# Text's quantised product as steps of the quantised attention's pipeline, and scales by two TensorE transposes

## The chip, the cores and the metric

The kernel runs on one core of one Trainium2 chip. The metric is the device time of one execution in microseconds (us). Three runs of the kernel before gave 1706.78, 1703.28 and 1702.84, a median of 1703.28.

## The reference, cut to what matters

The program is a two-layer decoder over 8192 tokens of 128 features (128 sequences of 64). It has six sublayers; the change touches the fifth, a "BitNet" cross attention. Each linear layer in it quantises its whole input with one scale:

```python
def bitnet_linear(x, W, b):
    w_scale = max(mean(|W|), 1e-5)
    qW = sign(W) * (|W| > 0.5 * w_scale)
    i_scale = max(max(|x|), 1e-8) / 127.0           # one number for the whole tensor
    qx = clip(round(x / i_scale), -128, 127)
    return einsum('...i,oi->...o', qx, qW) * (w_scale * i_scale) + b

vis          = bitnet_linear(dinov2_features, W_d2v, b_d2v)
image_embeds = bitnet_linear(vis, W_img, b_img)
fused        = bitnet_linear(text_embeddings, W_txt, b_txt)
for Wa, ba in ((W_att0, b_att0), (W_att1, b_att1)):
    kv = bitnet_linear(image_embeds, Wa, ba)
    k  = concatenate([kv, kv], axis=-1)
    attn  = softmax(einsum('bse,bpe->bsp', fused, k) / sqrt(128))
    fused = fused + 0.1 * einsum('bsp,bpe->bse', attn, k)
h = relu(bitnet_linear(concatenate([fused, mean of image_embeds]), W_f1, b_f1))
return bitnet_linear(h, W_f2, b_f2)
```

The scale needs the largest magnitude over all tokens and features. So a tensor must be whole before its quantising can begin, and features lie on partitions, so the last step of that maximum goes across partitions.

## The kernel before, in words

Tokens are worked in 16 groups of 512 (`NG = 16`). In this sublayer activations stand transposed: 128 features on partitions, tokens along the free axis, in the SBUF arrays G1, G2 and G3 of 128 x 8192. The order of work is written out by hand: a sublayer is a chain of blocks, inside a block each engine runs its own list of instructions in order with explicit semaphore waits, and at the end of a block the engines meet. `next_phase` adds a clearing of semaphores and a barrier.

`input_scale` (L837) makes one scale. VectorE reduces 17 partial maxima to one number a partition (L843), GpSimd takes the maximum over the 128 partitions (`partition_all_reduce`, L855), and VectorE makes from it `isc` (L845), `inv` and `osc`, the factors for quantising and for scaling the product back, and clears `stat`. It is called six times: ctx, vis, img, text, cat, hid. GpSimd makes one more reduction over partitions, a sum for the weights (L834), ahead of all these; the change leaves it. Between the calls text and cat GpSimd runs ordinary adds (L1082), and after hid it normalises for the last sublayer (L1555).

The text's part before is four serial pieces after its scale. `quantise` (L858) has ScalarE scale and round 1024 tokens at a time (L867) and VectorE convert to bf16 (L882). `bit_linear` (L886) multiplies by the ternary weights in 16 matmuls (L895), ScalarE scales out (L904) and VectorE takes partial maxima (L913), which are not used for the text. A small block restores `osc` and clears `stat` (L1124 to L1125). Then `next_phase` and `bit_attention` (L919) follow.

`bit_attention` runs two layers of 16 units as one software pipeline of 38 steps. Unit u works at step s = u + lag. Each engine's list for step s is:

- TensorE: scores of unit s-1 (L970), keys of unit s (L952, and L958 for the second layout), transposes of the probabilities of s-3 (L978), the weighted sum of s-4 (L991). Ahead of step 0 it runs 20 matmuls whose result isn't used (L1002).
- ScalarE: copy of the keys of unit s (L1011), exponentials of s-1 (L1016), copy of the transposed probabilities of s-3 (L1021).
- VectorE: update of `fused` for s-5 (L1062), copy of the second key layout of s (L1036), maximum and subtraction for s-1 (L1044, L1046), sum, reciprocal and division for s-2 (L1052, L1054, L1056). After the last step come 16 maxima over `fused` (L1075).
- GpSimd: 16 adds of a bias to x (L1082), which nothing in the pipeline waits for.

`bit_ffn` (L1177) quantises `fused` with 512-token pieces of the same two instructions (L1213 on ScalarE, L1220 on VectorE) and multiplies (L1196).

Of the kernel before, what the change touches and what calls it, by code (L numbers as in the profile page):

```python
# [833 lines left out]
            pool.partition_all_reduce(sb["wall"][:], sb["wsum"][:], P, bass.bass_isa.ReduceOp.add).then_inc(s_all, 1)  # L834


def input_scale(nc, sb, sem, tag, weight, parts=P, extra=None):  # L837

    s_max, s_all, s_a, s_b = (sem(n + tag) for n in ("max_", "allmax_", "iscale_", "inv_"))
    with nc.Block() as block:  # L840
        @block.vector
        def _(dve):
            dve.tensor_reduce(out=sb["amax"][:], in_=sb["stat"][:], axis=AX.X, op=ALU.max).then_inc(s_max, 1)  # L843
            dve.wait_ge(s_all, 1)
            dve.tensor_scalar(sb["isc"][:], sb["amaxall"][:], 1e-8, 1.0 / 127.0, ALU.max, ALU.mult).then_inc(s_a, 1)  # L845
            dve.wait_ge(s_a, 1)
            dve.reciprocal(sb["inv"][:], sb["isc"][:])
            dve.tensor_scalar(sb["osc"][:], sb["wscale"][:], sb["isc"][:, 0:1], None, ALU.mult).then_inc(s_b, 1)
            dve.wait_ge(s_b, 1)
            dve.memset(sb["stat"][:], 0.0)  # L850

        @block.gpsimd
        def _(pool):
            pool.wait_ge(s_max, 1)
            pool.partition_all_reduce(sb["amaxall"][:], sb["amax"][:], P, bass.bass_isa.ReduceOp.max).then_inc(s_all, 1)  # L855


def quantise(nc, sb, sem, tag, src, dst, parts=P):  # L858
# [60 lines left out]
def bit_attention(nc, sb, ps, sem, qimg):  # L919
# [4 lines left out]
        "kT", "kT_ready", "k", "k_ready", "s", "s_max", "s_shift", "s_exp"))  # L924
    s_su, s_rc, s_p, s_pt, s_ptc, s_o, s_u, s_ab = (S(n) for n in (
        "s_sum", "s_rec", "p", "pT", "pT_ready", "o", "updated", "absmax"))
    fused = sb["G3"]
    kT, kk, st, pT, mx, sm = (sb[n] for n in ("b_kT", "b_k", "b_s", "b_pT", "b_mx", "b_sm"))
    KT, KK, SS, PT, OO = ps[0], ps[1], ps[2:4], ps[6:8], ps[4:6]
    scale = DIM ** -0.5  # L930
    full = sb["ident"][:].bitcast(BF16)
    N, LAST = 2 * NG, 6
    name = lambda u: f"att{u // NG}"
    tokens = lambda u: slice(512 * (u % NG), 512 * (u % NG) + 512)
    osc = lambda u: sb["osc"][:, WS[name(u)]:WS[name(u)] + 1]

    def steps(program):
        for s in range(N + LAST):
            program(s)

    def at(s, lag):
        return s - lag if 0 <= s - lag < N else None

    def tiles(ap):
        return ap.rearrange("p (j n) -> p j n", j=4)

    with nc.Block() as block:
        @block.tensor
        def _(pe):
            def keys(u):  # L950
                after(pe, s_ktc, u)
                pe.matmul(KT[:, :], lhsT=sb["t_" + name(u)][:], rhs=qimg[:, tokens(u)], start=True, stop=True).then_inc(s_kt, 1)  # L952
                after(pe, s_kkc, u)
                for j in range(4):
                    for b in range(2):
                        n = 512 * (u % NG) + P * j + SEQ * b
                        at = SEQ * (2 * (j // 2) + b)
                        mm = pe.matmul(KK[64 * (j % 2):64 * (j % 2) + 64, at:at + SEQ], lhsT=qimg[:, n:n + SEQ],  # L958
                                       rhs=sb["t_" + name(u)][:, 0:64], start=True, stop=True)
                mm.then_inc(s_kk, 1)  # L960

            def scores(u):
                pe.wait_ge(s_ktc, u + 1)
                after(pe, s_u, u - NG + 1)
                after(pe, s_sh, u - 1)
                for j in range(4):
                    for b in range(2):
                        n = P * j + SEQ * b
                        f = 512 * (u % NG) + n
                        mm = pe.matmul(SS[u % 2][SEQ * b:SEQ * b + SEQ, SEQ * j:SEQ * j + SEQ], lhsT=fused[:, f:f + SEQ],  # L970
                                       rhs=kT[:, u % 2, n:n + SEQ], start=True, stop=True)
                mm.then_inc(s_s, 1)

            def turn(u):
                pe.wait_ge(s_p, u + 1)
                after(pe, s_ptc, u - 1)
                for i in range(2):
                    mm = pe.transpose(PT[u % 2][:, P * i:P * i + P], st[:, u % 4, P * i:P * i + P], sb["ident"][:])  # L978
                mm.then_inc(s_pt, 1)

            def mix(u):
                pe.wait_ge(s_ptc, u + 1)
                pe.wait_ge(s_kkc, u + 1)
# [20 lines left out]
            steps(program)  # L1004

        @block.scalar
        def _(act):
            def copy_kT(u):
                act.wait_ge(s_kt, u + 1)
                after(act, s_s, u - 1)  # L1010
                act.activation(kT[:, u % 2, :], KT[:, :], ACT.Identity, bias=sb["bb_" + name(u)][:, 0:1],  # L1011
                               scale=osc(u)).then_inc(s_ktc, 1)

            def exps(u):
                act.wait_ge(s_sh, u + 1)
                act.activation(st[:, u % 4, :], st[:, u % 4, :], ACT.Exp, scale=scale).then_inc(s_e, 1)  # L1016

            def copy_pT(u):
                act.wait_ge(s_pt, u + 1)
                after(act, s_o, u - 1)  # L1020
                act.activation(pT[:, u % 2, :], PT[u % 2][:, 0:2 * P], ACT.Copy).then_inc(s_ptc, 1)  # L1021

            def program(s):
                for lag, do in ((0, copy_kT), (1, exps), (3, copy_pT)):
                    u = at(s, lag)
                    if u is not None:
                        do(u)

            steps(program)

        @block.vector
        def _(dve):
            def copy_k(u):
                dve.wait_ge(s_kk, u + 1)
                after(dve, s_o, u - 5)
# [49 lines left out]
def bitnet(nc, sb, ps, sem, next_phase):  # L1085
# [12 lines left out]
    input_scale(nc, sb, sem, "ctx", "d2v")  # L1098
    quantise(nc, sb, sem, "ctx", ctxT, qa, CTX)
    bit_linear(nc, sb, ps, sem, "vis", "d2v", "bb_d2v", qa, sb["G3"], CTX)  # L1100
    input_scale(nc, sb, sem, "vis", "img")
    quantise(nc, sb, sem, "vis", sb["G3"], qb)
    bit_linear(nc, sb, ps, sem, "img", "img", "bb_img", qb, sb["G1"])
    input_scale(nc, sb, sem, "img", "att0")


    s_av = sem("averaged")
# [69 lines left out]
def bit_ffn(nc, sb, ps, sem, fused, qx):  # L1177
# [408 lines left out]
def decoder_kernel(nc, d, out, scratch):  # L1586

    with ExitStack() as ctx:
# [310 lines left out]
```

## Time and profile before

| | |
|---|---|
| median of the runs | 1703.28 us |
| profiled execution | 1700.38 us, span 1698.6 us |
| TensorE matmul busy | 1397.3 us (82%) |
| VectorE busy | 1245.6 us (73%) |
| ScalarE busy | 807.5 us (48%) |
| GpSimd busy | 425.6 us (25%) |
| text's quantising to the start of the attention's phase | 1178.0 to 1201.4 us of the span |
| attention's phase, to the last maximum | 1202.6 to 1318.2 us |

PE stands for TensorE's matmuls, PEld for its weight loads, DVE for VectorE, ACT for ScalarE and POOL for GpSimd. A row of the timeline gives start in us, duration in us, engine, line, operation, output and inputs, and in brackets how long the engine had been idle and which event ended that. Consecutive instructions of one line are merged, with their count behind an x. A busy share of the whole span is a mean over stages that have different limits, so the rows below are read stage by stage. A row of the windows gives a stretch of the span and its length, the busy us of PE, PEld, DVE, ACT and POOL with instruction counts, PEclk (the granted TensorE clock, 1.00 is 2.4 GHz and 0.50 is 1.2 GHz), the DMA share and GB/s.

### The profile page before, as it was taken

The page shows a single profiled execution, that of the slowest core. Times are in us where ns is not written, and L with a number is a line of the kernel's source. Part 1 is how long each engine was busy: PE and PEld are TensorE (multiplying, and loading weights), DVE is VectorE, ACT ScalarE, POOL GpSimd, SP SyncE. Part 2 cuts the span into 40 slices and gives each one's busy share as a digit, 9 for nine tenths or more (in the row PEclk, how much of TensorE's full clock was granted, in tenths as well). Part 3 has the DMA queues.
Part 4 walks back from the last instruction along what each step waited for, and adds up shares of the span by engine and source line. Part 5 has one row for each costly group of instructions (what it writes and reads, how often), then busy time and mean ns, then how long its engine had stood idle before and what let it go on. Part 6 is the DMA issues. An engine that isn't in the chain of part 4 may idle for free. (4 is left out here: it accounts for less than half of the span.)

```text
span 1698.6 us, 45515 instructions
## 1 busy us (share of the span) xinstructions
PE 1397.3 (82%) x18504; PEld 919.3 (54%) x18544; DVE 1245.6 (73%) x2573; ACT 807.5 (48%) x1212; POOL 425.6 (25%) x493
## 2 busy tenths in 40 slices
PE   4999998599999879969999996224675466899998
PEld 2677776277777623336777775002354134556666
DVE  4788887388888767746777776778799778465655
ACT  1567675255555357724444442464543246333331
POOL 2255554422221097232222310000400000412200
PEclk9999998799999979989999998555798579899999
DMA  5113110001001000000001010000000000234343
GB/s 229 20 19 75 39 22 8 6 17 20 19 19 20 9 0 1 1 2 17 18 16 19 15 19 3 1 0 0 2 3 2 0 1 1 52 79 100 84 108 89
DMA packets 25274, 49.00 MB, mean 29 GB/s; under 512 B 7280, under 2 KB 8304, under 8 KB 24432
## 3 DMA queue, kind: packets, MB, share of 16 engines
q1 hardware_dynamic: 25072, 46.14, 11.1%
q8 instruction: 148, 2.42, 0.6%
q14 instruction: 54, 0.44, 0.1%
HBM read 29.59 MB, written 4.72 MB: 20 GB/s over the span
## 5 line engine op out<-in xcount | busy, mean ns | idle before, releaser
L392 DVE TENSOR_REDUCE sb_ring<-banks 128x16 f32<-128x1024 f32 x192 | 234.6, 1222 | 108.0 <-PE banks L186 55.2
L323 ACT ACTIVATE sb_ring<-banks 128x1024 f32<-128x1024 f32 x192 | 196.5, 1024 | 192.2 <-PE banks L200 192.1
L395 DVE TENSOR_TENSOR sb_ring<-banks,sb_ring 128x1024 f32<-128x1024 f32 x192 | 235.1, 1224 | 6.6
L216 PE MATMUL banks<-sb_ring 128*64 128x18 f32 x6144 | 216.4, 214 | 3.4 <-DVE sb_ring L406 3.3
L216 PEld LDWEIGHTS banks<-sb_ring 128*64 128x64 f32 x6144 | 198.1, 140 | 33.4 <-issue 33.4
L200 PE MATMUL banks<-sb_pack_first,sb_ring 128*128 128x128 f32 x1536 | 208.5, 279 | 0.7 <-DVE sb_ring L395 0.7
L200 PEld LDWEIGHTS banks<-sb_pack_first,sb_ring 128*128 128x128 f32 x1536 | 169.1, 142 | 50.6 <-issue 48.8
L505 POOL TENSOR_SCALAR sb_ring<-sb_x,sb_mean,sb_rstd 128x128 f32<-128x128 f32 x120 | 93.5, 793 | 322.6 <-PE banks L150 322.6
L186 PE MATMUL banks<-sb_G,sb_ring 32*64 32x256 f32 x3072 | 132.6, 401 | 11.9 <-DVE sb_ring L395 11.5
L712 ACT ACTIVATE sb_G<-banks,sb_pack_rest 128x512 f32<-128x512 f32 x128 | 88.6, 780 | 44.2 <-PE banks L667 42.6
L1456 ACT ACTIVATE sb_ring<-banks 128x512 f32<-128x512 f32 x80 | 47.8, 597 | 127.9 <-PE banks L1405 127.9
L1520 DVE TENSOR_TENSOR sb_G<-banks,sb_ring 128x512 f32<-128x512 f32 x80 | 55.2, 691 | 58.7 <-PE banks L1406 32.8
L186 PEld LDWEIGHTS banks<-sb_G,sb_ring 32*64 32x64 f32 x3072 | 45.0, 130 | 92.3 <-DVE sb_ring L395 47.0
L1555 POOL TENSOR_SCALAR sb_ring<-sb_x,sb_mean,sb_rstd 128x128 f32<-128x128 f32 x56 | 45.4, 822 | 185.2 <-PE banks L1382 107.6
L1405 PE MATMUL banks<-sb_G,sb_pack_rest 128*128 128x512 f32 x160 | 84.9, 613 | 1.0 <-DVE sb_G L1520 1.0
L1406 PE MATMUL banks<-sb_G,sb_pack_rest 128*128 128x512 f32 x160 | 83.2, 602 | 0.0
L775 POOL TENSOR_SCALAR sb_ring<-sb_x,sb_mean,sb_rstd 128x128 f32<-128x128 f32 x64 | 62.3, 984 | 70.8 <-SPq L643 58.9
L317 ACT ACTIVATE sb_ring<-banks 64x512 f32<-64x512 f32 x96 | 60.8, 633 | 37.3 <-PE banks L169 36.6
L143 PE MATMUL banks<-sb_pack_first 128*128 128x512 bf16 x156 | 43.5, 433 | 40.0 <-PEq L66 40.0
L1413 PE MATMUL banks<-sb_pack_rest,sb_G 128*128 128x128 f32 x640 | 74.2, 275 | 2.6 <-DVE sb_G L1513 2.6
L1413 PEld LDWEIGHTS banks<-sb_pack_rest,sb_G 128*128 128x128 f32 x640 | 73.0, 192 | 4.7 <-DVE sb_G L1513 2.8
L415 DVE TENSOR_TENSOR sb_x<-banks,sb_x 128x128 f32<-128x128 f32 x128 | 37.3, 292 | 48.3 <-ACT sb_ring L328 36.1
(233 smaller groups left out, 2621.9 us busy)
## 6 DMA issues: line engine op xcount, KB each, us to landing
sb_G<-scratch_comb SPq DMA_DIRECT2D x64, 256.0 KB, 6.5
sb_G<-sb_ring SPq DMA_DIRECT2D x720, 16.0 KB
sb_x<-in_x SPq DMA_DIRECT2D x8, 512.0 KB, 7.1
out_x<-sb_x SPq DMA_DIRECT2D x8, 512.0 KB, 8.3
sb_G<-in_ctxT SPq DMA_DIRECT2D x4, 768.0 KB, 5.4
sb_G<-in_pack_early SPq DMA_DIRECT2D x1, 2688.0 KB, 16.0
sb_pack_rest<-in_pack_rest SPq DMA_DIRECT2D x1, 2399.5 KB, 21.1
scratch_comb<-sb_ring SPq DMA_DIRECT2D x8, 64.0 KB
```

The costliest lines, as they stand in the source:

```text
L186: mm = pe.matmul(ps[r][64 * b:64 * b + 64, 0:256], lhsT=qT[h, g % 2, n:n + 64], rhs=km[h, g % 2, :, n:n + 64], start=True, stop=not causal)
L200: mm = pe.transpose(ps[4 + c // 4][:, P * (c % 4):P * (c % 4) + P], sx[:, t % 2, P * c:P * c + P], sb["ident"][:])
L216: mm = pe.matmul(OB[h, 2 * VW * c:2 * VW * c + 2 * VW], lhsT=pt[:, t % 2, P * c + 64 * b:P * c + 64 * b + 64], rhs=vb[:, g % 2, j, b, c, : ...
L323: act.activation(pt[:, t % 2, :].rearrange("p (g n) -> p g n", g=2), sb["banks"][:, 4:6, :], ACT.Exp).then_inc(s_exp, 1)
L392: dve.tensor_reduce(out=nmx[:, t % 2, :].rearrange("p (g h) -> p g h", g=4), in_=scores, axis=AX.X, op=ALU.max).then_inc(s_max, 1)
L395: dve.tensor_tensor(heads(sx[:, t % 2, :]), scores, nmx[:, t % 2, :].rearrange("p (g h) -> p g h", g=4) .unsqueeze(3).to_broadcast([P, 4, ...
L505: ins = pool.tensor_scalar(xn[:, j, :], x[:, t, :], sb["mean"][:, t:t + 1], sb["rstd"][:, t:t + 1], ALU.subtract, ALU.mult)
L712: act.activation(hid[:, g % 2, c, :], EB[c % 4][:, :], ACT.Relu, bias=sb["b_1"][:, c:c + 1], scale=sb["w_1"][:, c:c + 1]).then_inc(s_hid, 1)
L775: ins = pool.tensor_scalar(xn[:, g % 2, j, :], x[:, t, :], sb["mean"][:, t:t + 1], sb["rstd"][:, t:t + 1], ALU.subtract, ALU.mult)
L1405: pe.matmul(ps[a][:, :], lhsT=sb["w_gate"][:, c, :], rhs=hT[:, tokens(g)], start=True, stop=True).then_inc(s_gate, 1)
L1406: pe.matmul(ps[a + 1][:, :], lhsT=sb["w_up"][:, c, :], rhs=hT[:, tokens(g)], start=True, stop=True).then_inc(s_up, 1)
L1413: mm = pe.matmul(DB[g % 2][:, P * j:P * j + P], lhsT=hid[:, g % 2, c, P * j:P * j + P], rhs=sb["w_down"][:, c, :], start=(c == 0), stop=(c ...
```

## The change

`quantise`, `bit_linear` and the small block of the text go. Their work becomes new steps of the attention's pipeline, which now starts at step -2 (`FIRST`), in 512-token groups. With g = s + 2, ScalarE rounds group g at the end of step s and VectorE converts it at the end of step s. TensorE multiplies group s + 1 at the start of step s, and ScalarE scales it out to `fused` at the start of step s. The product has one PSUM bank (`TX`); for that the transposed probabilities give up one of their two (`PT`). The keys' factors are read from `osc_img`. In `input_scale` TensorE turns the column of maxima to a row, VectorE reduces the row and spreads it, and TensorE turns it back to a column.

```diff
-def input_scale(nc, sb, sem, tag, weight, parts=P, extra=None):
+def input_scale(nc, sb, ps, sem, tag):
+    ROW, COL = ps[7][0:1, 0:P], ps[6][:, 0:1]
+        @block.tensor
+        def _(pe):
+            pe.wait_ge(s_max, 1)
+            pe.transpose(ROW, sb["amax"][:], sb["ident"][:]).then_inc(s_row, 1)
+            pe.wait_ge(s_spread, 1)
+            pe.transpose(COL, sb["amax_row"][0:1, :], sb["ident"][0:1, 0:1]).then_inc(s_col, 1)
...
             dve.tensor_reduce(out=sb["amax"][:], in_=sb["stat"][:], axis=AX.X, op=ALU.max).then_inc(s_max, 1)
-            dve.wait_ge(s_all, 1)
-            dve.tensor_scalar(sb["isc"][:], sb["amaxall"][:], 1e-8, 1.0 / 127.0, ALU.max, ALU.mult).then_inc(s_a, 1)
+            dve.wait_ge(s_row, 1)
+            dve.tensor_reduce(out=sb["amaxall"][0:1, :], in_=ROW, axis=AX.X, op=ALU.max).then_inc(s_one, 1)
+            dve.wait_ge(s_one, 1)
+            dve.tensor_copy(sb["amax_row"][0:1, :], sb["amaxall"][0:1, 0:1].to_broadcast([1, P])).then_inc(s_spread, 1)
+            dve.wait_ge(s_col, 1)
+            dve.tensor_scalar(sb["isc"][:], COL, 1e-8, 1.0 / 127.0, ALU.max, ALU.mult).then_inc(s_a, 1)
...
-            pool.partition_all_reduce(sb["amaxall"][:], sb["amax"][:], P, bass.bass_isa.ReduceOp.max).then_inc(s_all, 1)

 bit_attention:
-    KT, KK, SS, PT, OO = ps[0], ps[1], ps[2:4], ps[6:8], ps[4:6]
+    KT, KK, SS, OO, PT, TX = ps[0], ps[1], ps[2:4], ps[4:6], ps[6], ps[7]
-    N, LAST = 2 * NG, 6
+    N, LAST, FIRST = 2 * NG, 6, -2
+    def text(s, lag):
+        return s - FIRST - lag if 0 <= s - FIRST - lag < NG else None
 TensorE:
             def scores(u):
                 pe.wait_ge(s_ktc, u + 1)
+                if u < NG:
+                    pe.wait_ge(s_te, u + 1)
+            def fuse(g):
+                pe.wait_ge(s_tq, g + 1)
+                after(pe, s_te, g)
+                pe.matmul(TX[:, :], lhsT=sb["t_txt"][:], rhs=qt[:, g % 2, :], start=True, stop=True).then_inc(s_tp, 1)
             def turn(u):
                 pe.wait_ge(s_p, u + 1)
-                after(pe, s_ptc, u - 1)
+                after(pe, s_ptc, u)
             def program(s):
+                g = text(s, 1)
+                if g is not None:
+                    fuse(g)
                 for lag, do in ((1, scores), (0, keys), (3, turn), (4, mix)):
 ScalarE:
+            def round_text(g):
+                after(act, s_tq, g - 1)
+                act.activation(rnd[:, g % 2, :], fused[:, tokens(g)], ACT.Identity, bias=sb["roundc"][:, 0:1],
+                               scale=sb["inv"][:, 0:1]).then_inc(s_tr, 1)
+            def move_text(g):
+                act.wait_ge(s_tp, g + 1)
+                act.activation(fused[:, tokens(g)], TX[:, :], ACT.Identity, bias=sb["bb_txt"][:, 0:1],
+                               scale=sb["osc"][:, w:w + 1]).then_inc(s_te, 1)
             def program(s):
+                g = text(s, 1)
+                if g is not None:
+                    move_text(g)
                 for lag, do in ((0, copy_kT), (1, exps), (3, copy_pT)):
...
+                g = text(s, 0)
+                if g is not None:
+                    round_text(g)
 VectorE:
+            def quantise_text(g):
+                dve.wait_ge(s_tr, g + 1)
+                after(dve, s_tp, g - 1)
+                dve.tensor_scalar(qt[:, g % 2, :], rnd[:, g % 2, :], ROUND, 127.0, ALU.subtract, ALU.min).then_inc(s_tq, 1)
             def program(s):
                 for lag, do in ((5, update), (0, copy_k), (1, shift), (2, divide)):
...
+                g = text(s, 0)
+                if g is not None:
+                    quantise_text(g)

 bitnet:
-    input_scale(nc, sb, sem, "text", "txt")
-    quantise(nc, sb, sem, "text", sb["G3"], qb)
-    bit_linear(nc, sb, ps, sem, "txt", "txt", "bb_txt", qb, sb["G3"])
-            dve.tensor_copy(sb["osc"][:], sb["osc_img"][:])
-            dve.memset(sb["stat"][:], 0.0)
+    input_scale(nc, sb, ps, sem, "text")
     next_phase()
     bit_attention(nc, sb, ps, sem, qa)
```

## Rows read from the trace of the kernel before

**Rows 1.** Page, part 5: GpSimd's normalising for the last sublayer; busy, mean ns, idle.

```profile
L1555 POOL TENSOR_SCALAR sb_ring<-sb_x,sb_mean,sb_rstd 128x128 f32<-128x128 f32 x56 | 45.4, 822 | 185.2 <-PE banks L1382 107.6 <-issue 77.7
```

**Rows 2.** Windows: before the text's scale, in the pipeline's start, in its middle.

```profile
1160.00:1168.00 8.00, 5.56 (x22) 3.57 (x21) 8.00 (x26) 2.99 (x5) 0.00 (x0) 0.50 0.00 0
...
1216.00:1224.00 8.00, 6.00 (x134) 4.84 (x136) 7.53 (x19) 3.18 (x8) 8.00 (x8) 0.79 0.01 2
...
1227.00:1254.00 27.00, 19.54 (x547) 15.52 (x556) 26.00 (x77) 13.54 (x30) 0.39 (x1) 1.00 0.01 3
```

**Rows 3.** Timeline: from the text's scale to the first copy of keys.

```profile
1177.97 0.07 DVE L850 MEMSET sb_stat<- 128x17 f32 x1
...
1201.36 0.07 DVE L1125 MEMSET sb_stat<- 128x17 f32 x1
...
1202.59 6.42 PE L1002 MATMUL banks<-sb_pack_first 128*128 128x512 bf16 x20 [4.41 <-PEq L1605]
...
1209.52 0.48 DVE L1036 SCALAR_TENSOR_TENSOR sb_ring<-banks,sb_osc,sb_pack_rest 128x256 f32<-128x256 f32 x1 [8.09 <-PE banks L958]
1209.86 17.53 POOL L1082 TENSOR_TENSOR sb_x<-sb_x,sb_pack_rest 128x512 f32<-128x512 f32 x16 [32.47 <-issue]
```

**Rows 4.** Timeline: one step in the pipeline's middle, by its leading rows.

```profile
1248.73 0.47 DVE L1036 SCALAR_TENSOR_TENSOR sb_ring<-banks,sb_osc,sb_pack_rest 128x256 f32<-128x256 f32 x1
...
1249.59 0.69 PE L970 MATMUL banks<-sb_ring,sb_G 128*64 128x64 f32 x16
...
1250.03 0.42 ACT L1016 ACTIVATE sb_ring<-sb_ring 128x256 f32<-128x256 f32 x1 [1.46 <-DVE sb_ring L1046]
...
1250.35 0.37 ACT L1021 ACTIVATE sb_ring<-banks 128x256 f32<-128x256 f32 x1
...
1250.52 0.32 PE L958 MATMUL banks<-sb_t_att,sb_G 128*64 128x64 bf16 x8 [0.25 <-issue]
1250.57 0.42 DVE L1056 TENSOR_TENSOR sb_ring<-sb_ring 128x256 f32<-128x256 f32 x1
1250.63 0.78 ACT L1011 ACTIVATE sb_ring<-banks,sb_pack_rest,sb_osc 128x512 f32<-128x512 f32 x1
```

**Rows 5.** One line's instructions, L1036: count, ns min/median/max, first and last start.

```profile
L1036 DVE SCALAR_TENSOR_TENSOR sb_ring<-banks,sb_osc,sb_pack_rest x32: 470/474/484, 1209.5 to 1297.1; 128x256 f32<-128x256 f32 x32
```

**Rows 6.** Timeline: first quantising of bit_ffn, and later two 512-column matmuls in a row.

```profile
1327.02 2.93 ACT L1213 ACTIVATE sb_ring<-sb_G,sb_roundc,sb_inv 128x512 f32<-128x512 f32 x4 [22.25 <-PEq L1605]
...
1327.86 0.43 DVE L1220 TENSOR_SCALAR sb_G<-sb_ring 128x512 bf16<-128x512 f32 x1 [0.20 <-ACT sb_ring L1213]
1328.34 0.13 PEld L1196 LDWEIGHTS banks<-sb_G,sb_t_f 128*128 128x128 bf16 x2 [20.62 <-DVE sb_G L1220]
...
1380.81 0.38 PE L1270 MATMUL banks<-sb_G,sb_t_f 128*128 128x512 bf16 x1
...
1381.03 0.38 PE L1271 MATMUL banks<-sb_qavg,sb_t_f 128*128 128x512 bf16 x1
```

**Rows 7.** Timeline: scores and keys in the pipeline's start, at the lower clock.

```profile
1216.89 1.12 PE L970 MATMUL banks<-sb_ring,sb_G 128*64 128x64 f32 x16
...
1218.49 0.43 PE L958 MATMUL banks<-sb_t_att,sb_G 128*64 128x64 bf16 x8 [0.47 <-issue]
```

**Rows 8.** Timeline: VectorE beside GpSimd; then one line's instructions, L743, beside GpSimd.

```profile
1215.12 1.33 DVE L1056 TENSOR_TENSOR sb_ring<-sb_ring 128x256 f32<-128x256 f32 x1
...
L743 DVE CAST sb_G<-sb_G x16: 426/558/1414, 609.9 to 719.8; 128x512 bf16<-128x512 f32 x16
```

**Rows 9.** Timeline: the maximum over partitions for text, then for cat.

```profile
1177.42 0.15 DVE L845 TENSOR_SCALAR sb_isc<-sb_amaxall 128x1 f32<-128x1 f32 x1 [0.48 <-POOL sb_amaxall L855]
...
1318.52 0.29 DVE L1131 TENSOR_REDUCE sb_stat<-sb_avg 128x1 f32<-128x128 f32 x1 [0.31 <-PEq L947]
...
1325.58 0.15 DVE L845 TENSOR_SCALAR sb_isc<-sb_amaxall 128x1 f32<-128x1 f32 x1 [6.30 <-POOL sb_amaxall L855]
```

**Rows 10.** One line's instructions, L1163: fp32 transposes of 128 columns.

```profile
L1163 PE MATMUL banks<-sb_pack_first,sb_ring x64: 417/421/477, 1150.5 to 1174.6; 128*128 128x128 f32 x64
```

More of the change, by code:

```diff
@@ L834, in _ @@
             pool.partition_all_reduce(sb["wall"][:], sb["wsum"][:], P, bass.bass_isa.ReduceOp.add).then_inc(s_all, 1)
-def input_scale(nc, sb, sem, tag, weight, parts=P, extra=None):
-    s_max, s_all, s_a, s_b = (sem(n + tag) for n in ("max_", "allmax_", "iscale_", "inv_"))
+def input_scale(nc, sb, ps, sem, tag):
+    s_max, s_row, s_one, s_spread, s_col, s_a, s_b = (sem(n + tag) for n in (
+        "max_", "row_", "rowmax_", "spread_", "column_", "iscale_", "inv_"))
+    ROW, COL = ps[7][0:1, 0:P], ps[6][:, 0:1]
     with nc.Block() as block:
+        @block.tensor
[4 more added lines that the diff above has]
+            pe.transpose(COL, sb["amax_row"][0:1, :], sb["ident"][0:1, 0:1]).then_inc(s_col, 1)
         @block.vector
@@ L843, in _ @@
             dve.tensor_reduce(out=sb["amax"][:], in_=sb["stat"][:], axis=AX.X, op=ALU.max).then_inc(s_max, 1)
-            dve.wait_ge(s_all, 1)
-            dve.tensor_scalar(sb["isc"][:], sb["amaxall"][:], 1e-8, 1.0 / 127.0, ALU.max, ALU.mult).then_inc(s_a, 1)
+            dve.wait_ge(s_row, 1)
[4 more added lines that the diff above has]
+            dve.tensor_scalar(sb["isc"][:], COL, 1e-8, 1.0 / 127.0, ALU.max, ALU.mult).then_inc(s_a, 1)
             dve.wait_ge(s_a, 1)
             dve.reciprocal(sb["inv"][:], sb["isc"][:])
-            dve.tensor_scalar(sb["osc"][:], sb["wscale"][:], sb["isc"][:, 0:1], None, ALU.mult).then_inc(s_b, 1)
-            dve.wait_ge(s_b, 1)
+            dve.tensor_scalar(sb["osc"][:], sb["wscale"][:], sb["isc"][:, 0:1], None, ALU.mult)
             dve.memset(sb["stat"][:], 0.0)
-        @block.gpsimd
-        def _(pool):
-            pool.wait_ge(s_max, 1)
-            pool.partition_all_reduce(sb["amaxall"][:], sb["amax"][:], P, bass.bass_isa.ReduceOp.max).then_inc(s_all, 1)
 def quantise(nc, sb, sem, tag, src, dst, parts=P):
@@ L926, in bit_attention @@
         "s_sum", "s_rec", "p", "pT", "pT_ready", "o", "updated", "absmax"))
+    s_tr, s_tq, s_tp, s_te = S("t_rounded"), S("t_quantised"), S("t_product"), S("t_ready")
     fused = sb["G3"]
+    rnd, qt = sb["b_rnd"], sb["b_qt"]
     kT, kk, st, pT, mx, sm = (sb[n] for n in ("b_kT", "b_k", "b_s", "b_pT", "b_mx", "b_sm"))
-    KT, KK, SS, PT, OO = ps[0], ps[1], ps[2:4], ps[6:8], ps[4:6]
+    KT, KK, SS, OO, PT, TX = ps[0], ps[1], ps[2:4], ps[4:6], ps[6], ps[7]
     scale = DIM ** -0.5
     full = sb["ident"][:].bitcast(BF16)
-    N, LAST = 2 * NG, 6
+    N, LAST, FIRST = 2 * NG, 6, -2
     name = lambda u: f"att{u // NG}"
     tokens = lambda u: slice(512 * (u % NG), 512 * (u % NG) + 512)
-    osc = lambda u: sb["osc"][:, WS[name(u)]:WS[name(u)] + 1]
+    osc = lambda u: sb["osc_img"][:, WS[name(u)]:WS[name(u)] + 1]
     def steps(program):
-        for s in range(N + LAST):
+        for s in range(FIRST, N + LAST):
             program(s)
@@ L972, in scores @@
                 mm.then_inc(s_s, 1)
+            def fuse(g):
+                pe.wait_ge(s_tq, g + 1)
+                after(pe, s_te, g)
+                pe.matmul(TX[:, :], lhsT=sb["t_txt"][:], rhs=qt[:, g % 2, :], start=True, stop=True).then_inc(s_tp, 1)
             def turn(u):
                 pe.wait_ge(s_p, u + 1)
-                after(pe, s_ptc, u - 1)
+                after(pe, s_ptc, u)
                 for i in range(2):
-                    mm = pe.transpose(PT[u % 2][:, P * i:P * i + P], st[:, u % 4, P * i:P * i + P], sb["ident"][:])
+                    mm = pe.transpose(PT[:, P * i:P * i + P], st[:, u % 4, P * i:P * i + P], sb["ident"][:])
                 mm.then_inc(s_pt, 1)
@@ L1007, in _ @@
         def _(act):
+            def round_text(g):
[3 more added lines that the diff above has]
+            def move_text(g):
+                w = WS["txt"]
+                act.wait_ge(s_tp, g + 1)
+                act.activation(fused[:, tokens(g)], TX[:, :], ACT.Identity, bias=sb["bb_txt"][:, 0:1],
+                               scale=sb["osc"][:, w:w + 1]).then_inc(s_te, 1)
             def copy_kT(u):
@@ L1020, in copy_pT @@
                 after(act, s_o, u - 1)
-                act.activation(pT[:, u % 2, :], PT[u % 2][:, 0:2 * P], ACT.Copy).then_inc(s_ptc, 1)
+                act.activation(pT[:, u % 2, :], PT[:, 0:2 * P], ACT.Copy).then_inc(s_ptc, 1)
             def program(s):
+                g = text(s, 1)
+                if g is not None:
+                    move_text(g)
                 for lag, do in ((0, copy_kT), (1, exps), (3, copy_pT)):
@@ L1097, in _ @@
                               apply_absolute_value=True)
-    input_scale(nc, sb, sem, "ctx", "d2v")
+    input_scale(nc, sb, ps, sem, "ctx")
     quantise(nc, sb, sem, "ctx", ctxT, qa, CTX)
     bit_linear(nc, sb, ps, sem, "vis", "d2v", "bb_d2v", qa, sb["G3"], CTX)
-    input_scale(nc, sb, sem, "vis", "img")
+    input_scale(nc, sb, ps, sem, "vis")
     quantise(nc, sb, sem, "vis", sb["G3"], qb)
     bit_linear(nc, sb, ps, sem, "img", "img", "bb_img", qb, sb["G1"])
-    input_scale(nc, sb, sem, "img", "att0")
+    input_scale(nc, sb, ps, sem, "img")
     s_av = sem("averaged")
@@ L1117, in bitnet @@
     turn_x(nc, sb, ps, sem, "text")
-    input_scale(nc, sb, sem, "text", "txt")
-    quantise(nc, sb, sem, "text", sb["G3"], qb)
-    bit_linear(nc, sb, ps, sem, "txt", "txt", "bb_txt", qb, sb["G3"])
-    with nc.Block() as block:
-        @block.vector
-        def _(dve):
-            dve.tensor_copy(sb["osc"][:], sb["osc_img"][:])
-            dve.memset(sb["stat"][:], 0.0)
+    input_scale(nc, sb, ps, sem, "text")
     next_phase()
@@ L1131, in _ @@
             dve.tensor_reduce(out=sb["stat"][:, NG:NG + 1], in_=sb["avg"][:], axis=AX.X, op=ALU.max, apply_absolute_value=True)
-    input_scale(nc, sb, sem, "cat", "f1")
+    input_scale(nc, sb, ps, sem, "cat")
     next_phase()
@@ L1246, in _ @@
             dve.tensor_tensor(sb["stat"][:, 0:NC], sb["hmax"][:], sb["bb_f1"][:], ALU.add)
-    input_scale(nc, sb, sem, "hid", "f2")
+    input_scale(nc, sb, ps, sem, "hid")
     s_c = sem("f2_offset")
@@ L1705, in decoder_kernel @@
         part("b_pT", 2, 256)
+        part("b_rnd", 2, 512)
+        sb["b_qt"] = ring[:, at[0]:at[0] + 512].bitcast(BF16).rearrange("p (r n) -> p r n", r=2)
+        at[0] += 512
         part("b_mx", 2, 4)
@@ L1722, in decoder_kernel @@
         for name, width in (("wsum", 7), ("wall", 7), ("wscale", 7), ("wthr", 7), ("wnthr", 7), ("osc", 7),
-                            ("osc_img", 7), ("roundc", 1), ("stat", 17), ("amax", 1), ("amaxall", 1), ("isc", 1),
+                            ("osc_img", 7), ("roundc", 1), ("stat", 17), ("amax", 1), ("amaxall", 1), ("isc", 1), ("amax_row", P),
                             ("inv", 1), ("avg", BATCH), ("hmax", 4)):
```

## The prediction

> **What bounds the kernel now.** I read the page first, then windows over the stages, then the timeline of the stages that the change touches. The page's shares (TensorE 82%, VectorE 73%) are means over unlike stages. The windows show the difference: in the middle of the quantised attention's pipeline TensorE is busy 19.5 of 27 us and VectorE 26.0 of 27 [rows 2]. VectorE sets the pace there, and TensorE has slack. The text's part ahead of it is serial: from the clear that ends the text's scale (1178.04) to the clear that ends its small block (1201.43) nothing of the attention runs, and the phase starts 1.16 us later with 20 idle matmuls of 6.42 us [rows 3].
>
> I call K(s) the start of VectorE's copy of the keys of unit s, the first thing in its step that needs TensorE's work of that step. K(0) is 1209.52 [rows 3], the last one, K(31), is 1297.1 [rows 5], and the one at 1248.73 [rows 4] is K(14): VectorE has 8 instructions a step, 77 of them in 27 us are 9.6 steps or about 2.8 us each [rows 2], so 48.4 us are 17 steps of 2.845.
>
> **The front: what is gained.** Before, the way from the end of the text's scale to K(0) is 1209.52 - 1178.04 = 31.5 us [rows 3]. After, counted from the same point: 1.16 to the phase's first matmul and 6.42 for the idle matmuls make 7.6. Group 0 is rounded and converted under them. Its product takes 0.38 [rows 6], ScalarE's scaling out 0.78 (the keys' copy of the same shape [rows 4]), which ends at 8.8. Only then can ScalarE round group 1: 0.84 from its start to VectorE's start, 0.43 for the conversion, 0.05 to TensorE [rows 6]. That is 10.1. The product of group 1 holds TensorE for 0.22 (start to start of two such matmuls [rows 6]), the keys for 0.56 (1.25 less the scores' 0.69 [rows 4]), and with a hand-over of 0.05 K(0) is at 10.95. Gain: 31.5 - 10.95 = 20.5 us.
>
> **The pipeline: what is lost.** Here I follow the order of the lists, since each engine works its own in order. TensorE begins step s with the product of group s + 1. That waits for VectorE's conversion of the group, which is the very last instruction of VectorE's step s - 1. Behind the waiting product stand the scores of s - 1 and the keys of s, and VectorE's step s cannot pass its copy of keys without them. Before, TensorE ran scores and keys while VectorE was still dividing: the keys were done at 1250.84 while the division began at 1250.57 and ended at 1250.99 [rows 4]. This cover goes. Moreover, the conversion waits for ScalarE's rounding, which is the last of ScalarE's step, behind the exponentials, which wait for this step's subtraction. So one loop goes through all of a step:
>
> - from K to the exponentials 1.30, to the copy of the probabilities 0.32, to the next instruction of ScalarE 0.28 [rows 4];
> - rounding to conversion 0.84, conversion 0.43, to TensorE 0.05, product 0.22 [rows 6];
> - scores and keys 1.25 (1249.59 to 1250.84 [rows 4]), to VectorE 0.05.
>
> The sum is 4.74 us a step in place of 2.845. VectorE is then late no more through its own work but through TensorE: its update (two instructions) hides in the wait. The first step has no exponentials: the keys' copy ends about 0.5 after K(0), and with 0.84 + 0.43 + 0.05 + 0.22 + 1.25 + 0.05 it lasts 3.4. The product of group 15 is in step 14, so K(0) to K(14) become 3.4 + 13 x 4.74 = 65.0 us, against 1248.73 - 1209.52 = 39.2 [rows 3, 4]: a loss of 25.8. From K(14) on, nothing of the text is left and the pace is the old one. The one bank of transposed probabilities costs nothing: the copy that it waits for is a step old. At the upper clock the pipeline and its front together lose 25.8 - 20.5 = 5.3 us.
>
> **TensorE's clock** is now in that loop. At the lower level scores and keys took 1216.89 to 1218.92, 2.03 in place of 1.25 [rows 7], and the product would take about 0.43 in place of 0.22: 0.99 a step, 13.9 over 14, and 0.5 in the front. Which level will it be? TensorE does 19.54 / 27 x 2.845 = 2.06 us of work a step, with the product 2.4, of 4.74: half busy, with a stretch of some 2 us idle. At 72% the clock stood at 1.00, in the pipeline's start with its gaps it fell to 0.79 over 8 us, and with 5.56 of 8 us busy at the lower level it didn't rise [rows 2]. I take half of the loss, 7.0; both ends, 0 and 14.4, stay for the range. By the Trainium skill ("TensorE: Matmul & The Clock Gate", the section on the second HAM failure mode) short idle spells between groups of matmuls let the clock swing between its two levels; that would give the middle case, where either single level gives an end.
>
> **GpSimd beside VectorE.** Its 17.5 us of adds start 7.3 us into the phase as before [rows 3], now over K(0) to K(3). Beside it a division took 1.33 in place of 0.42 [rows 4, 8]. The division has 0.5 of slack in the new loop, the conversion none. A conversion of this shape in another stage beside GpSimd took 0.43 to 1.41, median 0.56 [rows 8]. Some five conversions: 0.7 to 5.0 us; nearest to the median with one or two bad ones, 1.5.
>
> **The six scales.** VectorE's wait for GpSimd was 0.48 for text, and 6.30 for cat [rows 9]; I read the other four calls as like text's. GpSimd had done other work just ahead of cat, so I take the 5.8 as its change of program, which goes with the instruction. The new chain: two transposes of at most 0.42 each at the lower clock [rows 10], a reduction of 128 columns 0.29 [rows 9], a copy to a row between 0.07 (a clear [rows 3]) and 0.29, say 0.20, and five hand-overs of 0.05 to 0.06: 1.6 us. Five calls lose 1.1 each, cat gains 4.7: +0.8. Bounds: with transposes of 0.22 and the cheapest copy a chain of 1.0, -2.7 in all; with a chain twice as long, 3.2, +10.5. That GpSimd also starts its normalising for the last sublayer earlier gains nothing: it has 185 us idle ahead of that line's instructions, 107.6 of it waiting for TensorE [rows 1].
>
> The skill speaks against this edit ("GPSIMD Engine Reference", section "Key points"): partition-axis reductions are what GpSimd is to be used for. By it all six chains would be dearer than the call. For five I agree from the rows; at cat the trace has 6.30.
>
> **The sum**, against the profiled execution's 1700.38 (span 1698.6): 25.8 - 20.5 + 7.0 + 1.5 + 0.8 = +14.6, or 1715.0. The median of the runs is 2.9 above the profiled one, so 1718.
>
> **Rivals.**
> - *The loop at one clock level.* Upper throughout: 5.3 + 1.5 + 0.8 = +7.6, 1711. For it speaks the 1.00 at 72% work; against it the fall to 0.79 in the start [rows 2]. Lower throughout: + 14.4, 1725.
> - *The pipeline hides the text* (faster). If the engines' lists slip past each other so that VectorE stays the only bound, the price is its own 16 x 0.43 = 6.9, and the time -20.5 + 6.9 + 1.5 + 0.8 = -11.3, 1692. VectorE has so little idle and TensorE and ScalarE so much that shares alone say this. It decides if the product of group s + 1 finds its conversion a step old. The lists say it does not: even is reached where 3.4 + 13 steps are 39.2 + 18.2, at a step of 4.15 us, and 4.74 is worked out.
> - *GpSimd's delay at cat isn't the call's* (the change doesn't do what it says): the 5.8 stays as something else at that boundary, +20.4, 1724.
> - *The new chain is at its long end*, 3.2 us: 9.7 more, 1728. This is also the result by the rule for reductions.
>
> **Chances.** Forecast 0.45 (alone 1713 to 1723), upper clock 0.22, lower clock 0.15, hidden 0.10, cat 0.04, long chain 0.04. A difference under 0.3% (5 us) can't be told from none; the upper clock case with cheap transposes and little contention reaches into that. So faster 0.12, same 0.10, slower 0.78. The range goes from 1704 (upper clock, cheap scales) to 1731 (lower clock with half the worst of the rest).
>
> **What would show it.** In the changed kernel's timeline K to K should be near 4.7 to 5.7 over the first 14 steps, then 2.85; the matmul of the text should start right behind the conversion, and the copy of the keys right behind the keys. VectorE should be some 70% busy there and idle for TensorE. K(0) should come 11 us after the text's scale. POOL should be gone from the scales, with about 1.6 us from the maximum to `isc` in all six, cat too. I am wrong if K to K is under 4.15 early on, or if the clock stays at one level; a scale chain above 2 us would spoil that term.

## The result

The changed kernel took 1721.41 us (median of 4 runs, 1717.91 to 1728.55) against 1704.2 us for the kernel before (1702.84 to 1706.78). The ratio is 1.011, with a 95% interval of 1.0079 to 1.014. It is slower by 17.2 us, where 14.6 were forecast.

The profiled execution of the changed kernel took 1717.91 us, its span is 1716.1. The windows (columns as in [rows 2]) show the pipeline with text, then, in the last row, without.

```profile
1200.00:1210.00 10.00, 4.96 (x53) 3.17 (x54) 4.17 (x9) 4.45 (x7) 6.45 (x6) 0.50 0.00 0
1210.00:1220.00 10.00, 5.31 (x75) 3.48 (x75) 5.59 (x16) 5.06 (x10) 0.00 (x0) 0.50 0.01 2
1220.00:1230.00 10.00, 6.15 (x109) 4.43 (x109) 5.43 (x16) 5.37 (x10) 0.00 (x0) 0.58 0.00 1
1230.00:1240.00 10.00, 6.85 (x118) 4.90 (x120) 6.25 (x18) 5.20 (x10) 0.00 (x0) 0.59 0.01 2
1240.00:1250.00 10.00, 6.50 (x118) 4.76 (x120) 5.93 (x17) 5.23 (x9) 0.00 (x0) 0.67 0.01 2
...
1290.00:1310.00 20.00, 14.50 (x407) 11.49 (x414) 19.27 (x58) 9.76 (x22) 0.00 (x0) 1.00 0.01 3
```

VectorE, the bound before with 26.0 of 27 us [rows 2], is busy 42 to 63% in these stretches with text; the prediction had expected some 70%. TensorE's mean granted clock is 0.50 at first, its lower level, and 0.58 to 0.67 later. Without text both are as before. One step with text, from K(4) to K(5), in the timeline of the changed kernel answers [rows 4]; L1080 is the copy of keys, the K of the prediction:

```profile
1215.55 0.48 DVE L1080 SCALAR_TENSOR_TENSOR sb_ring<-banks,sb_osc_img,sb_pack_rest 128x256 f32<-128x256 f32 x1 [2.67 <-PE banks L970]
...
1216.86 0.42 ACT L1049 ACTIVATE sb_ring<-sb_ring 128x256 f32<-128x256 f32 x1 [0.90 <-DVE sb_ring L1090]
1217.18 0.37 ACT L1054 ACTIVATE sb_ring<-banks 128x256 f32<-128x256 f32 x1
...
1217.45 0.80 ACT L1032 ACTIVATE sb_ring<-sb_G,sb_roundc,sb_inv 128x512 f32<-128x512 f32 x1
1218.28 0.43 DVE L1075 TENSOR_SCALAR sb_ring<-sb_ring 128x512 bf16<-128x512 f32 x1 [0.46 <-ACT sb_ring L1032]
...
1218.77 0.61 PE L991 MATMUL banks<-sb_ring,sb_t_txt 128*128 128x512 bf16 x1 [1.58 <-DVE sb_ring L1075]
1219.30 0.94 PEld L984 LDWEIGHTS banks<-sb_ring,sb_G 128*64 128x64 f32 x16 [0.43 <-issue]
...
1220.89 0.43 PE L970 MATMUL banks<-sb_t_att,sb_G 128*64 128x64 bf16 x8 [0.47 <-issue]
...
1221.37 0.48 DVE L1080 SCALAR_TENSOR_TENSOR sb_ring<-banks,sb_osc_img,sb_pack_rest 128x256 f32<-128x256 f32 x1 [2.00 <-PE banks L970]
```

Read it from start to start: exponentials (L1049) 1.31 after K, the copy of probabilities (L1054) 0.32 later, the rounding (L1032) 0.27 later, conversion (L1075) 0.83, product (L991) 0.49, scores (L984) 0.53, the end of the keys (L970) 2.02 after that, the next K 0.05. Each row starts where the one before lets it. This step is at the lower clock, 5.82 us.

The two scales that [rows 9] shows, in the changed kernel: text's, whose 0.17 us of maximum end at 1178.18, then the start and the end of cat's chain.

```profile
1178.01 0.17 DVE L852 TENSOR_REDUCE sb_amax<-sb_stat 128x1 f32<-128x17 f32 x1 [0.32 <-PEq L1181]
...
1178.23 0.37 PE L846 MATMUL banks<-sb_pack_first,sb_amax 128*1 128x128 f32 x1 [1.99 <-DVE sb_amax L852]
1178.64 0.28 DVE L854 TENSOR_REDUCE sb_amaxall<-banks 1x1 f32<-1x128 f32 x1 [0.47 <-PE banks L846]
1178.96 0.21 DVE L856 COPY sb_amax_row<-sb_amaxall 1x128 f32<-1x128 f32 x1
...
1179.23 0.26 PE L848 MATMUL banks<-sb_pack_first,sb_amax_row 1*128 1x1 f32 x1 [0.62 <-DVE sb_amax_row L856]
1179.53 0.16 DVE L858 TENSOR_SCALAR sb_isc<-banks 128x1 f32<-128x1 f32 x1 [0.35 <-PE banks L848]
...
1341.11 0.17 DVE L852 TENSOR_REDUCE sb_amax<-sb_stat 128x1 f32<-128x17 f32 x1 [0.36 <-PEq L1168]
...
1342.63 0.16 DVE L858 TENSOR_SCALAR sb_isc<-banks 128x1 f32<-128x1 f32 x1 [0.35 <-PE banks L848]
```

The chain, from the end of the maximum to `isc`, is 1.35 us at both places, and 1.34 or 1.35 in the other four. Before, it was 6.30 at cat, and 0.48 to 0.51 in the other five.

**How the runs are compared.** The profiled executions differ by some us in stages that no edit touches. So beside the times I use the fifth sublayer alone, from the first VectorE instruction of its layer norm (L69) to that of the next sublayer's. Before, these two starts are

```profile
1053.06 0.27 DVE L69 TENSOR_TENSOR sb_mean<-sb_st 128x64 f32<-128x64 f32 x1 [1.01 <-PEq L1605]
...
1440.67 0.27 DVE L69 TENSOR_TENSOR sb_mean<-sb_st 128x64 f32<-128x64 f32 x1 [0.82 <-PEq L1605]
```

or 387.6 us. In the changed kernel the stretch is 1051.14 to 1458.80, 407.7. The table has all kernels. Sublayer is this stretch in the profiled execution, and the last column is the time between the starts of the keys' copies K(0) and K(14), read from the timeline of each. A ratio is to runs of the kernel before in the same session; their medians were 1704.2, 1704.9, 1704.3 and, for the last ratio, 1701.9. The median of "scales only" counts one of its ten runs that took 1915.18 us at a granted clock of 0.728, in place of 0.90 to 0.91, and its ratio does not.

| kernel | time, us | ratio (95%) | sublayer | K(0) to K(14) |
|---|---|---|---|---|
| before | 1704.2 | | 387.6 | 39.2 |
| changed | 1721.4 | 1.0079 to 1.014 | 407.7 | 77.7 |
| scales only | 1701.1 | 0.9959 to 1.0001 | 387.2 | 39.2 |
| text only | 1722.5 | 1.0081 to 1.0148 | 406.8 | 78.6 |
| rounding early | 1714.3 | 1.0037 to 1.0091 | 397.8 | 70.6 |
| idle matmuls | 1714.5 | 1.0037 to 1.0081 | 398.7 | 71.3 |
| older conversion | 1688.8 | 0.9886 to 0.9949 | 375.8 | 49.6 |
| older conversion, rounding early | 1688.6 | 0.9873 to 0.9931 | 371.1 | 45.1 |
| the same, adds late | 1681.9 | 0.9876 to 0.9912 | 370.6 | 43.3 |
| before, no adds | 1690.7, one run | | 380.4 | 37.3 |
| changed, no adds | 1724.6, one run | | 405.0 | 76.7 |

### The profile page after: what moved, and what is told of

It reads as the page before. It is cut to its first block and busy times, and to the rows that moved or that the text cites. A ratio compares the mean times of both kernels' runs of the same rounds, so it can differ in the third digit from the quotient of the medians.

```text
span 1716.1 us, 45401 instructions
## 1 busy us (share of the span) xinstructions
PE 1408.5 (82%) x18516; PEld 927.2 (54%) x18556; DVE 1239.4 (72%) x2575; ACT 812.8 (47%) x1220; POOL 422.8 (25%) x487
## 5 line engine op out<-in xcount | busy, mean ns | idle before, releaser
L317 ACT ACTIVATE sb_ring<-banks 64x512 f32<-64x512 f32 x96 | 60.8, 634 | 37.3 <-PE banks L169 36.5
L415 DVE TENSOR_TENSOR sb_x<-banks,sb_x 128x128 f32<-128x128 f32 x128 | 37.3, 291 | 48.5 <-ACT sb_ring L328 36.2
```

## The experiments

**The two parts of the change, each alone.** First the new `input_scale` in the kernel before, then the old one in the changed kernel:

```diff
-def input_scale(nc, sb, sem, tag, weight, ...)      # GpSimd's partition_all_reduce
+def input_scale(nc, sb, ps, sem, tag)               # two transposes; the text's part as before
```

> The kernel before with only the new scale chain (two transposes), the text's part as it was. My theory: five calls lose 1.35 - 0.48 = 0.87 us each and cat gains 6.30 - 1.35 = 4.95 us, together -0.6 us, so about 1703.6 us, not to be told from before; in the trace the wait from the maximum to isc is 1.35 us in all six, cat too. Rival (the 5.8 us at cat belong to the boundary and not to the call): cat's wait stays near 6 us, or the time appears at the next wait, and the kernel is +5 us, 1709. The skill's rule for partition reductions (GPSIMD Engine Reference, Key points) would have all six dearer, also 1709 or more.

Measured: 1701.06 us, ratio 0.998 (0.9959 to 1.0001), which can't be told from before; the sublayer is 0.4 us shorter. The wait at cat is gone (maximum ends at 1322.05, `isc` at 1323.39), and nothing else in the sublayer became longer for it. So the 5.8 us were the call's, and the chain takes nearly all of them back: 0.87 at each of the five other calls, and its own 1.35 in place of 0.48 at cat.

> The kernel after with the old scale call on GpSimd, the text still in the pipeline. My theory: the whole loss is the pipeline's, so it stays, +18 us against before plus the 0.6 us that the scales gave: about 1722 us. K to K of the first 14 steps 4.8 or 5.8 us as in the kernel after. Rival (the scales' transposes cause part of the loss, by their chain or by what they do to TensorE's clock): 1712 or less.

Measured: 1722.48 us, sublayer 406.8, K(0) to K(14) 78.6, and the wait at cat is 6.19 again. The whole loss is the pipeline's. The sublayer is 0.9 us shorter than the changed kernel's, where the old scales should have made it 0.6 longer: from text's `isc` to K(0) it took 11.1 us in place of 13.0, a stretch that varied by as much between kernels that do the same work in it.

**The product takes a conversion that is a step old.** Same work, one step more in the pipeline:

```diff
-    N, LAST, FIRST = 2 * NG, 6, -2
+    N, LAST, FIRST = 2 * NG, 6, -3
-                g = text(s, 1)     # TensorE's product, ScalarE's scaling out
+                g = text(s, 2)
```

> The kernel after, with the pipeline begun one step earlier (-3) and the text's product and scaling out two steps behind the conversion in place of one, so that the product of step s finds a conversion that is a step old. The work is the same. Theory of the loop: VectorE is the bound again with its own 0.43 us more, K to K 2.85 + 0.43 = 3.3 us, K(0) to K(14) about 46 us in place of 77.7, so 1721 - 32 = 1689 us, faster than both kernels. Rival (TensorE's lower clock is the cause by itself): the clock stays at the lower level, where a step's TensorE work is 3.7 to 3.9 us, K(0) to K(14) 54 us, 1698 us. Rival (ScalarE's added work of 1.5 us a step is the bound): K to K stays over 4 us, 1706 or more.

Measured: 1688.78 us, ratio 0.9917 (0.9886 to 0.9949), faster than both kernels. That the 1689 came out is in part luck. K(0) to K(14) is 49.6 us where 46 were expected, so 28.2 of the sublayer's 31.9 us were gained there, 1.5 between `isc` and K(0), and the rest in small parts elsewhere. The clock recovers without idle matmuls: its mean is 0.63 early in the pipeline, while GpSimd's adds run, and 1.00 later. In the windows of this kernel:

```profile
1195.00:1205.00 10.00, 6.74 (x83) 4.22 (x85) 7.58 (x17) 8.03 (x14) 10.00 (x10) 0.63 0.00 0
...
1215.00:1225.00 10.00, 5.76 (x157) 4.36 (x163) 8.41 (x24) 7.63 (x14) 0.00 (x0) 1.00 0.01 2
```

The length of the step was a miss: 3.73 us, not 3.3. The timeline of this kernel shows why, with the same pattern in each step:

```profile
1214.44 0.42 ACT L1049 ACTIVATE sb_ring<-sb_ring 128x256 f32<-128x256 f32 x1 [1.00 <-DVE sb_ring L1090]
...
1215.03 0.81 ACT L1032 ACTIVATE sb_ring<-sb_G,sb_roundc,sb_inv 128x512 f32<-128x512 f32 x1
...
1215.86 0.43 DVE L1075 TENSOR_SCALAR sb_ring<-sb_ring 128x512 bf16<-128x512 f32 x1 [0.46 <-ACT sb_ring L1032]
1216.21 0.75 DVE L1106 SCALAR_TENSOR_TENSOR sb_G<-banks,sb_G 128x256 f32<-128x256 f32 x2
```

The copy of keys no longer waits for TensorE, but VectorE still waits 0.46 us for a rounding that ScalarE has queued behind the exponentials of this step. I had left this second, shorter loop out of the expectation.

**The rounding ahead of the exponentials**, first alone in the changed kernel:

```diff
-                for lag, do in ((0, copy_kT), (1, exps), (3, copy_pT)): ...
-                round_text(g)
+                copy_kT(...)
+                round_text(g)
+                for lag, do in ((1, exps), (3, copy_pT)): ...
```

> The kernel after, with ScalarE's rounding moved ahead of the exponentials in its list; nothing else. Theory of the loop: rounding leaves the loop, the conversion then waits only for VectorE's division (ends 2.27 us behind K in place of the conversion's start at 2.75 to 2.8), so 0.5 us less in each of 13 steps, 6 to 7 us, about 1714 us: a part of the loss and no more. Rival (the conversion's place in VectorE's list alone makes the loop, ScalarE has slack): no change, 1721. Rival (ScalarE alone holds it): K to K near 3.3, 1690.

Measured: 1714.26 us. Steps are 4.29 and 5.27 us at the two clock levels in place of 4.83 and 5.82. Now the conversion starts behind the division without a wait, and the wait for TensorE is left. Measured from K, the conversion starts at 2.19 us in place of 2.73:

```profile
1238.27 0.42 DVE L1102 TENSOR_TENSOR sb_ring<-sb_ring 128x256 f32<-128x256 f32 x1
1238.62 0.42 DVE L1077 TENSOR_SCALAR sb_ring<-sb_ring 128x512 bf16<-128x512 f32 x1
...
1239.09 0.39 PE L991 MATMUL banks<-sb_ring,sb_t_txt 128*128 128x512 bf16 x1 [1.72 <-DVE sb_ring L1077]
...
1241.04 0.48 DVE L1082 SCALAR_TENSOR_TENSOR sb_ring<-banks,sb_osc_img,sb_pack_rest 128x256 f32<-128x256 f32 x1 [1.34 <-PE banks L970]
```

**Idle matmuls against the clock's fall**, in the changed kernel:

```diff
             def fuse(g):
+                after(pe, s_te, g)
+                for _ in range(5 if g > 1 else 0):
+                    pe.matmul(TX..., lhsT=full[:, 0:P], rhs=full..., start=True, stop=True)   # 512 columns
                 pe.wait_ge(s_tq, g + 1)
-                after(pe, s_te, g)
```

> The kernel after with five idle 512-column bf16 matmuls into the text's bank ahead of each wait for a conversion, from group 2 on, put into TensorE's idle time; their result is overwritten. Theory (the loop's length depends on the clock, 4.83 us a step at the upper level and 5.82 at the lower, and the gaps let the clock fall): the clock stays near 1.00, K(0) to K(14) is 3.4 to 5 + 13 x 4.83, about 67 in place of 77.7 us, so about 1711 us. Rival (the lower clock comes from something else, or does not matter): 1721 or more, since the idle matmuls at the lower level take 2.1 us and can push the product back.

Measured: 1714.45 us where 1711 were expected; the sublayer is 9.0 us shorter than the changed kernel's, 6.5 of them between K(0) and K(14). The windows of this kernel:

```profile
1200.00:1230.00 30.00, 21.06 (x241) 11.49 (x243) 15.54 (x37) 16.17 (x25) 12.04 (x11) 0.80 0.00 1
1230.00:1270.00 40.00, 29.14 (x554) 17.79 (x562) 26.82 (x74) 24.48 (x42) 0.00 (x0) 1.00 0.01 2
```

From K(4) to K(14) the mean granted clock is 0.98, and these ten steps are 4.83 to 4.91 us. Before that it still fell, and the conversions beside GpSimd were long (1.25, 0.58, 1.10 and 1.31 us), so K(0) to K(14) is 71.3 and not 67. So in this pipeline filling TensorE's gaps keeps the clock up, and the lower clock costs a step the 1 us that was worked out.

**Both orders together**, the older conversion and the early rounding:

> Both single changes together: the text's product two steps behind the conversion (pipeline from step -3) and ScalarE's rounding ahead of the exponentials. In the run with the older conversion K to K was 3.73 us, and each conversion still sat 0.46 us idle for its rounding. Theory: with the rounding early that goes too, K to K is VectorE's own 2.85 + 0.43 = 3.28 us, 14 steps save 6 us: 1682 to 1683 us. Rival (ScalarE, with moved work of some 3.0 us a step, becomes the bound): K to K stays at 3.7, 1689.

Measured: the step is 3.18 us and the sublayer 371.1, 4.6 less than with the older conversion alone, where 6 were expected. From 1216 to 1236 us VectorE is busy 19.4 of 20 us, so it is the bound again. The time does not show the gain: 1688.62 us against 1688.78, with 1682 to 1683 expected. The profiled execution of this kernel reached the sublayer at 1057.97, that of the other at 1053.69, in stages that the edit does not touch. Whether such stages also hid the gain in the other runs, whose times go from 1680.78 to 1691.15, is not shown.

**GpSimd's adds left out** (this part of the sum for x is missing in both kernels), in the kernel before and in the changed one:

```diff
         def _(pool):
-            for g in range(NG): ... pool.tensor_tensor(v, v, sb["bB_f2"]..., ALU.add)
+            pass
```

> The kernel before without GpSimd's 16 adds of a bias to x in the attention's phase (that part of the sum is left out). Theory (the 6.30 us at cat are GpSimd's change of program, because it did other work just ahead of it): the wait at cat is 0.48 us as in the other five calls, and the time is 5.8 us less plus up to 2 us for VectorE undisturbed, 1696 to 1699. Rival (the delay belongs to the boundary or to GpSimd's long idle time): the wait at cat stays near 6.3 us.

Measured: the wait at cat in this kernel is that of every other call,

```profile
1315.30 0.15 DVE L845 TENSOR_SCALAR sb_isc<-sb_amaxall 128x1 f32<-128x1 f32 x1 [0.48 <-POOL sb_amaxall L855]
```

in place of 6.30 [rows 9]. The sublayer is 7.2 us shorter: 5.8 at cat and 2.0 in K(0) to K(14), with 0.6 given back elsewhere. The single time, 1690.7, is below the 1696 expected: 13.5 us less than before, of which the sublayer accounts for 7.2. The rest lies outside the sublayer, where nothing was edited.

> The kernel after without the same adds (left out of the sum). Theory (VectorE's conversions of 0.66 to 0.92 us and the division of 0.90 in the first four steps are GpSimd's doing): all 16 conversions take 0.41 to 0.43 us, K(0) to K(3) is 1 to 1.5 us shorter at the same clock, the whole about 1719 us. Rival (they are long because of the clock or the start): some stay over 0.6 us.

Measured: all 16 conversions take 0.43 us, and K(0) to K(14) is 76.7, 1.0 less. The adds cost the changed kernel 1 us there. The single time of 1724.6 is not lower, where 1719 were expected: the sublayer is 2.6 us shorter, but this execution reached the sublayer 9 us later than the changed kernel's (1060.12 against 1051.14).

**The adds after the text**, on top of both orders:

```diff
         def _(pool):
+            pool.wait_ge(s_te, NG)
             for g in range(NG):
```

> The kernel with the older conversion and the early rounding, with GpSimd's 16 adds to x held back until all text groups are moved out. Theory (the adds lengthen whatever VectorE does in SBUF beside them, and in the steps with text that is two kinds of instructions, the conversion and the division): conversions are all 0.42 us, K(0) to K(14) falls from 45.1 to about 42 us, and some divisions in steps 14 to 20 grow from 0.42 to 0.5 to 1.3 us, 2 us again; the fifth sublayer from its first to the next one's first VectorE instruction takes 370 us in place of 371.1, the whole 1683 to 1688 us. Rival (the adds cost nothing where the pipeline has slack for them): the sublayer gains the whole 3 us, 368.

Measured: 1681.93 us, ratio 0.9894 (0.9876 to 0.9912), the lowest median. All conversions take 0.42 to 0.43 us, K(0) to K(14) is 43.3, and some later divisions grow, with four steps of 3.32 us in place of 2.85:

```profile
1238.45 0.91 DVE L1102 TENSOR_TENSOR sb_ring<-sb_ring 128x256 f32<-128x256 f32 x1
...
1251.75 0.43 DVE L1102 TENSOR_TENSOR sb_ring<-sb_ring 128x256 f32<-128x256 f32 x1
```

K(0) to K(31) is 93.6 us against 93.5 without the edit, so the adds only moved their cost. The sublayer's 370.6 against 371.1 comes from ahead of the text's scale. The time is 6.7 us lower than without the edit, but the kernel before was 2.4 lower too in that session, and the two ratios, 0.9894 and 0.9902, can't be told apart.

## Why the prediction was right, by its steps

- **The loop.** Its mechanism was right, and the experiments part its pieces. Worked out 4.74 us at the upper clock, measured 4.83; the missing 0.09 a step is 1.2 us in all. Taking the wait away (older conversion) gave back 28 us of K(0) to K(14); starting the conversion 0.54 earlier gave back 0.54 to 0.55 a step. The first step was mis-sized: 3.4 us forecast, 5.03 measured. In it the rounding starts 0.87 after K(0) and not 0.5, as the copy of keys ahead of it had waited for the scaling out of group 1; 0.23 more are the conversion's beside GpSimd, and 1.09 the lower clock's.
- **The clock** was the term that was mis-sized most. I took half of the steps at the lower level, 7.0 us with the front. In the changed kernel without adds K(0) to K(14) is 76.7 in place of 65.0, and ten of the 14 steps are at the lower level, which makes some 10 us. The first six steps are all at it, with a mean granted clock of 0.50 from 1200 to 1220; then steps of 5.82 and 4.83 us mix. Ahead of the first exponentials ScalarE also loaded a table:

```profile
1197.52 0.48 DVE L1080 SCALAR_TENSOR_TENSOR sb_ring<-banks,sb_osc_img,sb_pack_rest 128x256 f32<-128x256 f32 x1 [2.67 <-PE banks L970]
...
1197.94 1.28 ACT L1049 ACT_TABLE_LOAD   x1
...
1199.24 0.42 ACT L1049 ACTIVATE sb_ring<-sb_ring 128x256 f32<-128x256 f32 x1
```

  The exponentials start 1.72 us after K(1) and not 1.31, part of that step's 6.46. The Trainium skill tells of short idle spells between groups of matmuls that let the clock swing between its levels ("TensorE: Matmul & The Clock Gate", on the second HAM failure mode). The trace agrees as to the swing from the sixth step on; its idle spell is TensorE's wait of 1.58 us for the conversion. "One level throughout" is refuted both ways.
- **The front.** Forecast a gain of 20.5 us; measured 31.5 - (1192.49 - 1180.03) = 19.0: K(0) came 12.5 us after the text's scale and not 11. The 20 idle matmuls took 7.39 us in place of 6.42, the phase's start 1.49 in place of 1.16, and the conversion of group 1 0.84 in place of 0.43 beside GpSimd. The idle matmuls took 5.89 to 6.56 us in the other kernels with text in the pipeline, so this term varies by over 1 us.
- **Contention.** 1.5 forecast, 1.0 measured. By the Trainium skill ("GPSIMD Engine Reference", "Key points") GpSimd shares its SBUF interfaces with VectorE, and contends with instructions that have two SBUF inputs or run in a 2-port mode. The traces agree as to two inputs: a division took 0.90 in place of 0.42, while reductions from PSUM beside the adds kept their 0.41. Conversions, which have one input, took up to 0.92 in the changed kernel and 1.31 in others, in place of 0.43; in which mode they run no trace shows.
- **The scales.** Forecast +0.8, measured 5 x 0.87 - 4.95 = -0.6, and -0.4 in the sublayer of the kernel that has the scales only. The chain was 1.35 us where 1.6 were taken; the second transpose, of one column, took 0.26 and not 0.42. The Trainium skill says to use GpSimd for reductions over partitions ("GPSIMD Engine Reference", "Key points"). The traces agree at five calls, 0.48 against 1.35 us, and not at cat, 6.30 against 1.35.
- **The sum** by terms as measured: 38.5 in K(0) to K(14), 0.5 more to K(31) (48.8 against 48.3), -19.0 in front, -0.6 for the scales, 19.4 together, and the sublayer is 20.1 longer. Of the 0.7 between, some 0.5 lie ahead of the text's scale and 0.3 behind the last one. The profiled execution is 17.5 us longer, since the stages outside the sublayer were 2.6 us shorter in it. So that 14.6 came within 3 us of the 17.2 is partly luck: in the sublayer the forecast was 5.5 short, and the terms' misses had both signs.
- **Rivals.** That the pipeline hides the text fell for this order of lists (break-even 4.15 us a step, measured 5.55 on average), and came true for another order of the same instructions, at 3.18 us a step. That the delay at cat isn't the call's fell too.
- **The single bank** of transposed probabilities was never given its second half back. In the changed kernel the transposes start right behind the keys, and the kernel with both orders, which has the same single banks, runs at VectorE's own pace of 3.18 us a step. So it costs nothing at that pace.

## What to carry to other kernels

When work is added to a software pipeline, follow the in-order list of each engine around one step and add up every loop that closes through them: an instruction at the head of one engine's list that waits for one at the tail of another's puts both lists in series, however idle the engines are. Let the consumer take a result that is a step older, and place a producer ahead of anything in its list that waits within the step. Ask of each call that an engine seldom makes what it did just before: the call at cat was 13 times as dear as the other five.

## What the runs showed of the hardware

- VectorE waited 6.30 us for GpSimd's first reduction over partitions after ordinary adds (6.19 in the text-only kernel), and 0.48 with the adds left out, as for the others. The adds had ended some 90 us before, so the change of program came only with the call. In the trace of the kernel before, the call's line (L855) has these two instructions of GpSimd's sequencer (POOLq) at cat, and none at its other five calls:

```profile
L855 POOLq MODIFY_POOL_CONFIG  x2: 11/11/11, 1319.3 to 1319.4; - x2
```

- With TensorE waiting 1.58 us for the conversion in a step, ten of 14 steps ran at the lower clock, 5.82 us in place of 4.83. With five idle 512-column matmuls in that wait the mean granted clock was 0.98 from K(4) to K(14), and with the older conversion 1.00 from 1215 to 1225.
- Stages ahead of every edit differed by up to 10 us between profiled executions of different kernels (the fifth sublayer was reached at 1050.35 to 1060.12 us). The cause stays open.
